# Pads spread over SyncE's row-load rounds, biases moved ahead of the pads, and the read-back summed in eight pieces by two engines

### Which function is being tuned?

```python
def _L0_ffn_ref(x, g1, g2, W1, b1, W2, b2):     # x: (16, 128, 128)
    ...
    c1 = ...   # softmax weights of the best 2 of 8 groups
    c2 = ...   # softmax weights of the best 2 of 8 experts in each group
    h = jax.nn.relu(jnp.einsum('td,gdeh->tgeh', xt, W1) + b1)   # 128 -> 256
    y = jnp.einsum('tgeh,gehd->tged', h, W2) + b2               # 256 -> 128
    group_out = jnp.einsum('tged,tge->tgd', y, c2)
    out = jnp.einsum('tgd,tg->td', group_out, c1)
    return out.reshape(B, S, d)
...
h = h + _L0_ffn_ref(_layernorm(h, axis=-1), ...)
```

### Which lines change?

Four things change. The pads of the first 32 experts are issued by SyncE early, as before; the other 32 leave ScalarE's queue and are issued by SyncE inside its rounds 1 and 2 of row loads, one pad after each row, and rounds 1 to 3 are unrolled and each waits for its own experts' pads. TensorE, ScalarE and VectorE load their registers before the biases instead of after them; ScalarE's copies for the biases no longer stand behind pads, and VectorE adds the biases ahead of part of its zeroing. TensorE's warming matmuls ahead of the first tile (`SPINS`) go from 14 to 10. And the outputs are read back, summed and stored in eight pieces of two batches each, pieces 1 and 4 summed by GpSimd.

```diff
-    WARM, SPINS = 5, 14
+    WARM, SPINS = 5, 10
...
-    BY_SP = 4
-    PADS_EARLY = 3
+    PADS_EARLY = 4
     LATE = 9
+    BACK, BY_POOL = 2, (1, 4)
...
@@ SyncE
+            def pad_regs_in(k):
+                sp.load(pad_regs, pad_at[0:1, k * PR:(k + 1) * PR])
+
+            def pad(k, r):
+                row = sp.snap(pad_regs[r], min_val=0, max_val=NE * REGION - P)
+                sp.dma_start(x_rows[bass.ds(row, P), :], pad_rows[:]).then_inc(s(f"padded{k // 2}"), 16)
+
             sp.wait_ge(s("table_ready"), 1)
-            for k in range(BY_SP):
-                sp.load(pad_regs, pad_at[0:1, k * PR:(k + 1) * PR])
+            for k in range(PADS_EARLY):
+                pad_regs_in(k)
                 for r in range(PR):
-                    row = sp.snap(pad_regs[r], min_val=0, max_val=NE * REGION - P)
-                    sp.dma_start(x_rows[bass.ds(row, P), :], pad_rows[:]).then_inc(
-                        s("padded_first" if k < 2 else "padded_rest"), 16)
+                    pad(k, r)
...
-            sp.wait_ge(s("padded_first"), 16 * (5 + 2 * PR))
+            sp.wait_ge(s("padded_first"), 16 * 5)
+            sp.wait_ge(s("padded0"), 16 * 2 * PR)
...
-            sp.wait_ge(s("padded_rest"), 16 * (NE - 2 * PR))
-            with sp.Fori(1, NT // RING) as it:
+            rounds = NE // RING
+            for it in range(1, rounds):
+
+                sp.load(row_regs, tab_r[0:1, it * RING:(it + 1) * RING])
+                sp.wait_ge(s(f"padded{it}"), 16 * 2 * PR)
+                for r in range(RING):
+                    rows_in(it, r)
+                    k = PADS_EARLY + 2 * (it - 1) + r // PR
+                    if k < NE // PR:
+                        if r % PR == 0:
+                            pad_regs_in(k)
+                        pad(k, r % PR)
+            with sp.Fori(rounds, NT // RING) as it:
...
-            for c in range(NCH):
-                sp.dma_start(y_in[:, c, :].rearrange("p (q n) -> p q n", q=CH),
-                             y_rows[c * CH * P * PICKS:(c + 1) * CH * P * PICKS, :].rearrange(
-                                 "(q p j) d -> p q (j d)", j=PICKS, q=CH)).then_inc(s(f"y_in{c}"), 16)
+            for c in range(B // BACK):
+                sp.dma_start(y_in[:, c, :].rearrange("p (q n) -> p q n", q=BACK),
+                             y_rows[c * BACK * P * PICKS:(c + 1) * BACK * P * PICKS, :].rearrange(
+                                 "(q p j) d -> p q (j d)", j=PICKS, q=BACK)).then_inc(s(f"y_in{c}"), 16)
...
@@ GpSimd
+            pool.wait_ge(s("bias_added"), NCH)
+            for i, c in enumerate(BY_POOL):
+                pool.wait_ge(s(f"y_in{c}"), 16)
+                picks = y_in[:, c, :].rearrange("p (q j d) -> p q j d", q=BACK, j=PICKS)
+                hc = h[:, c * BACK:(c + 1) * BACK, :]
+                for j in range(PICKS):
+                    if j:
+                        pool.wait_ge(s("summed_pool"), PICKS * i + j)
+                    nc.gpsimd.tensor_tensor(hc, hc, picks[:, :, j, :], ALU.add).then_inc(s("summed_pool"), 1)
...
@@ TensorE: moved from behind the biases to ahead of them
+            regs = [pe.alloc_register(f"expert_p{r}") for r in range(EXPERT_WORDS)]
+            pe.wait_ge(s("table_ready"), TABLES)
+            pe.load(regs, tab_e[0:1, :])
             combine_turned(0)
...
@@ ScalarE
-            def pads(k):
-                lo = (BY_SP + k) * PR
-                act.load(regs[0:PR], pad_at[0:1, lo:lo + PR])
-                for r in range(PR):
-                    row = act.snap(regs[r], min_val=0, max_val=NE * REGION - P)
-                    act.dma_start(x_rows[bass.ds(row, P), :], pad_rows[:]).then_inc(s("padded_rest"), 16)
-
-            for k in range(PADS_EARLY):
-                pads(k)
+            act.wait_ge(s("table_ready"), TABLES)
+            act.load(regs, tab_e[0:1, :])
             for c in range(NCH):
                 combT_copy(c)
-            for k in range(PADS_EARLY, NE // PR - BY_SP):
-                pads(k)
...
-            for c in range(NCH):
-                act.wait_ge(s("summed"), c + 1)
-                act.dma_start(out[c * CH:(c + 1) * CH].rearrange("q p d -> p q d"), h[:, c * CH:(c + 1) * CH, :]
-                              ).then_inc(s("stored"), 16)
+            for c in range(B // BACK):
+                if c in BY_POOL:
+                    act.wait_ge(s("summed_pool"), PICKS * (BY_POOL.index(c) + 1))
+                else:
+                    act.wait_ge(s("summed"), len([k for k in range(c + 1) if k not in BY_POOL]))
+                act.dma_start(out[c * BACK:(c + 1) * BACK].rearrange("q p d -> p q d"),
+                              h[:, c * BACK:(c + 1) * BACK, :]).then_inc(s("stored"), 16)
...
@@ VectorE
-            for c in range(NCH):
+            def zeroed(c):
                 lo = c * (NB // NCH)
                 V.memset(y_blocks[:, lo:lo + NB // NCH + (c == NCH - 1), :], 0.0).then_inc(s("blocks_zero"), 1)
-                biases(c)
+
+            regs = [dve.alloc_register(f"block{r}") for r in range(BLOCK_WORDS)]
+            dve.wait_ge(s("table_ready"), TABLES)
+            dve.load(regs[0:32], tab_b[0:1, 0:32])
+            dve.load(regs[32:], tab_b[0:1, 32:BLOCK_WORDS])
+            biases(0)
+            biases(1)
+            zeroed(0)
+            biases(2)
+            zeroed(1)
+            biases(3)
+            zeroed(2)
+            zeroed(3)
...
-            for c in range(NCH):
+            for c in range(B // BACK):
+                if c in BY_POOL:
+                    continue
```

More of the change, by code:

```diff
@@ L227, in tower_kernel @@
         word_b = take([1, BLOCK_WORDS])
-        y_in = experts[:].rearrange("p e w -> p (e w)")[:, 0:N * PICKS].rearrange("p (c n) -> p c n", c=NCH)
+        y_in = experts[:].rearrange("p e w -> p (e w)")[:, 0:N * PICKS].rearrange("p (c n) -> p c n", c=B // BACK)
         xfT = sb("xfT", [P, CH, P])
@@ L888, in task_down @@
                 ins.then_inc(s("y_ps"), 1)
-            regs = [pe.alloc_register(f"expert_p{r}") for r in range(EXPERT_WORDS)]
-            pe.wait_ge(s("table_ready"), TABLES)
             pe.wait_ge(s("experts_in"), 16 * 2 * -(-(NE - LATE) // E))
             pe.wait_ge(s("bias_added"), NCH)
-            pe.load(regs, tab_e[0:1, :])
             pe.wait_ge(s("nearly_sent"), 1)
@@ L1123, in combT_copy @@
                 nc.scalar.copy(combT[:, c % 2, :], scores[0:NE, 2 * (c % 2), :]).then_inc(s("combT"), 1)
-            act.wait_ge(s("table_ready"), 1)
             regs = [act.alloc_register(f"expert{r}") for r in range(EXPERT_WORDS)]
-            def pads(k):
-                lo = (BY_SP + k) * PR
-                act.load(regs[0:PR], pad_at[0:1, lo:lo + PR])
-                for r in range(PR):
-                    row = act.snap(regs[r], min_val=0, max_val=NE * REGION - P)
-                    act.dma_start(x_rows[bass.ds(row, P), :], pad_rows[:]).then_inc(s("padded_rest"), 16)
-            for k in range(PADS_EARLY):
-                pads(k)
+            act.wait_ge(s("table_ready"), TABLES)
+            act.load(regs, tab_e[0:1, :])
             for c in range(NCH):
                 combT_copy(c)
-            for k in range(PADS_EARLY, NE // PR - BY_SP):
-                pads(k)
-            act.wait_ge(s("table_ready"), TABLES)
             act.wait_ge(s("experts_in"), 16 * 2 * -(-(NE - LATE) // E))
@@ L1162, in relu @@
                                      bias=w_now[:, t % W_BUFS, FF:FF + 1]).then_inc(s("hT0"), 1)
-            act.load(regs, tab_e[0:1, :])
             for t in range(AHEAD):
@@ L1173, in _ @@
                     w1_copy(t + AHEAD)
-            for c in range(NCH):
-                act.wait_ge(s("summed"), c + 1)
-                act.dma_start(out[c * CH:(c + 1) * CH].rearrange("q p d -> p q d"), h[:, c * CH:(c + 1) * CH, :]
-                              ).then_inc(s("stored"), 16)
-            act.wait_ge(s("stored"), 16 * NCH)
+            for c in range(B // BACK):
[5 more added lines that the diff above has]
+                              h[:, c * BACK:(c + 1) * BACK, :]).then_inc(s("stored"), 16)
+            act.wait_ge(s("stored"), 16 * (B // BACK))
         @block.vector
@@ L1616, in summed_up @@
                                        ALU.add).then_inc(s("y_summed"), 1)
-            regs = [dve.alloc_register(f"block{r}") for r in range(BLOCK_WORDS)]
-            dve.wait_ge(s("table_ready"), TABLES)
             dve.wait_ge(s("blocks_zero"), NCH)
-            dve.load(regs[0:32], tab_b[0:1, 0:32])
-            dve.load(regs[32:], tab_b[0:1, 32:BLOCK_WORDS])
             xT_copy(0)
@@ L1640, in _ @@
                 fin.start()
-                picks = y_in[:, c, :].rearrange("p (q j d) -> p q j d", q=CH, j=PICKS)
-                hc = h[:, c * CH:(c + 1) * CH, :]
+                picks = y_in[:, c, :].rearrange("p (q j d) -> p q j d", q=BACK, j=PICKS)
+                hc = h[:, c * BACK:(c + 1) * BACK, :]
                 for j in range(PICKS):
```

### What does the profiler show before the change?

The page is one execution under the profiler, slowest core; times in us unless marked ns, Lnnn a source line. Parts: engine busy times, 40 slices in busy tenths (PEclk is TensorE's granted clock), DMA queues, the critical chain, the costliest instruction groups (busy, mean ns, idle before and its releaser), DMA issues.

```text
span 356.4 us, 10606 instructions
## 1 busy us (share of the span) xinstructions
PE 272.5 (76%) x2494; PEld 226.6 (64%) x2494; DVE 267.2 (75%) x1019; ACT 176.8 (50%) x492; POOL 179.0 (50%) x323
## 2 busy tenths in 40 slices
PE   4897889899899771412194999999999999999400
PEld 1664556666676550301081799999999999999400
DVE  5776352579989969787662599998899889898456
ACT  2344644477767554310011466676777776666100
POOL 7014430210477577777740166445776767777300
PEclk9698878999999785555555999999999999999855
DMA  3799999930011111119998754333443343431196
GB/s 59 144 353 354 349 350 292 243 73 2 3 55 56 32 53 53 54 53 203 192 170 189 203 151 118 96 92 88 103 107 101 97 103 99 101 100 40 32 370 210
DMA packets 64432, 49.41 MB, mean 139 GB/s; under 512 B 7482, under 2 KB 60281, under 8 KB 64377
## 3 DMA queue, kind: packets, MB, share of 16 engines
q1 hardware_dynamic: 53386, 36.96, 40.5%
q0 software_dynamic: 4096, 8.53, 7.7%
q10 hardware_dynamic: 6894, 3.29, 4.3%
HBM read 30.46 MB, written 18.29 MB: 137 GB/s over the span
## 4 chain that ended last, share of the span: by engine, by line
PE 63%; DVE 18%; issue 5%; ACTq 5%; ACT 4%; DMA 3%; POOL 1%; DVEq 0%; SPq 0%; POOLq 0%
PE scores L877 9%; PE routed L886 8%; PE context L886 7%; PE turned L877 4%; PE projected L877 4%; PE scores L870 4%; PE scores L687 3%; PE scores L704 3%; DVE h L1644 3%; ACTq L1133 3%; ACTq L1130 2%; PE context L721 2%; PE scores L707 2%; PE scores L858 2%; PE projected L658 2%
## 5 line engine op out<-in xcount | busy, mean ns | idle before, releaser
L534 POOL DMA_INDIRECT dispatched_rows<-experts,pick_row x64 | 64.0, 999 | 24.8 <-issue 17.6
L566 POOL DMA_INDIRECT expert_outputs<-stage_area,block_rows_i x64 | 64.1, 1002 | 18.6 <-POOL block_rows_i L564 17.5
L1161 ACT ACTIVATE stage_area<-scores,stage_area 128x128 f32<-128x128 f32 x128 | 47.0, 368 | 46.3 <-PE scores L877 40.9
L1155 ACT COPY stage_area<-experts 128x258 f32 x128 | 51.6, 405 | 3.4 <-issue 2.1
L877 PE MATMUL scores<-stage_area 128*128 128x128 f32 x256 | 52.3, 286 | 0.5 <-DVE stage_area L1597 0.4
L877 PEld LDWEIGHTS scores<-stage_area 128*128 128x128 f32 x256 | 40.3, 197 | 2.7 <-DVE stage_area L1597 2.6
L1597 DVE COPY stage_area<-scores 128x128 f32<-128x128 f32 x128 | 35.8, 280 | 7.9 <-PE scores L870 7.8
L886 PE MATMUL routed<-experts,stage_area 128*128 x256 | 39.4, 276 | 0.4 <-ACT stage_area L1161 0.4
L886 PE MATMUL context<-experts,stage_area 128*128 x256 | 39.4, 276 | 0.1
L1302 DVE TENSOR_REDUCE stage_area<-scores 128x4 f32<-128x512 f32 x32 | 21.6, 683 | 21.1 <-PE scores L687 21.0
L870 PE MATMUL scores<-ident,stage_area 128*128 128x128 f32 x128 | 34.9, 273 | 0.0
(11 more groups left out here) (274 smaller groups left out, 593.7 us busy)
## 6 DMA issues: line engine op xcount, KB each, us to landing
experts<-in_L_ffn_W_dram SPq DMA_DIRECT2D x12, 1024.0 KB, 11.9
stage_area<-dispatched_rows SPq DMA_DIRECT2D x128, 66.0 KB
dispatched_rows<-pad_rows SPq DMA_DIRECT2D x4, 1056.0 KB
experts<-expert_outputs SPq DMA_DIRECT2D x4, 1024.0 KB, 9.0
experts<-in_L_ffn_W_dram SPq DMA_DIRECT2D x18, 128.0 KB
dispatched_rows<-pad_rows SPq DMA_DIRECT2D x33, 66.0 KB
dispatched_rows<-pad_rows ACTq DMA_DIRECT2D x32, 66.0 KB
experts<-in_L_ffn_W_dram SPq DMA_DIRECT2D x2, 896.0 KB, 11.2
```

Of the source, the lines that this page charges most:

```text
L534: nc.gpsimd.indirect_dma_start(x_rows, bass.IndirectOffsetOnAxis(ap=pick_row[:, c % 2, q, j:j + 1], axis=0), payload[:, c % 2, q, j, :], N ...
L566: nc.gpsimd.indirect_dma_start(y_rows, bass.IndirectOffsetOnAxis(ap=block_rows_i[:, b:b + 1], axis=0), y_blocks[:, b, :], None).then_inc(s ...
L1155: nc.scalar.copy(w_now[:, t % W_BUFS, :], experts[:, bass.ds(e, 1), 0:FF + FC].squeeze(1)).then_inc(s("w1_now"), 1)
L1161: nc.scalar.activation(hT_t[:, t % 2, 0, :], h_bank[0][t % 2][:, 0:128], ACT.Relu, bias=w_now[:, t % W_BUFS, FF:FF + 1]).then_inc(s("hT0"), 1)
```

### How fast was the old version?

| | |
|---|---|
| profiled execution | 358.19 us |
| span of the profile | 356.4 us |
| PE busy | 272.5 us (76%) |
| DVE busy | 267.2 us (75%) |
| ACT busy | 176.8 us (50%) |
| POOL busy | 179.0 us (50%) |
| chain that ended last | PE 63%, DVE 18%, issue 5%, ACTq 5%, ACT 4%, DMA 3% |
| L877, PE, matmuls of the first layer into `scores` | x256, 52.3 us, 286 ns each |
| L1644, DVE, sums at the end | 3% of the chain |
| L1133 and L1130, ACTq, pads and the load of their addresses | 3% and 2% of the chain |

### Faster or slower?

The kernel now needs 2.9% more time.

The changed kernel took 367.75 us (median of 4 runs, 366.93 to 370.96) against 358.02 us for the kernel before (356.4 to 359.58): ratio 1.0289, 95% interval 1.0203 to 1.0375, so 2.9% slower. The profiled execution took 370.96 us with a span of 369.2 us; it is the slowest of the four, so its rows show a difference of 12.8 us where the medians show 9.7.

What follows compares the result with a forecast made beforehand. Two clocks were taken to run: SyncE's issue of row loads and pads, then the read-back and sums after the last tile. 356.9 + 8 - 3.5 = 361.4, lowered to 360.5 us for a cheaper register load; range 352 to 367.

Steps and rivals of the forecast that it cites:

- the rounds: SyncE's rounds 1 and 2, row loads with 32 pads between: 49 us of issues, expert stage ending about 8 us later.
- the end: Read-back and sums after the last tile: eighths, two of eight on GpSimd, and a halved last store gain 3.5 us.
- The early start: TensorE's first tile: starts near 190 us instead of 197.5, 7 us gained, then spent waiting for tiles 17 to 48.
- a cheaper register load: SyncE's register loads, put at 2.2 us each in the rounds: cheaper ones pull the sum from 361.4 to 360.5 us.

### Why was the prediction wrong: the rounds right in kind and too small, the end with the wrong sign?

The prediction was 360.5 us, range 352 to 367, slower the likeliest. The kernel took 367.75 us: slower as forecast, outside the range. Two terms of the sum failed. The end was put down as a gain of 3.5 us and brought none, and SyncE's slower rounds were put at 8 us and cost 10 to 11.

**The main cause, as forecast.** The changed kernel is slower because SyncE issues 32 zero-row writes (the pads) between the loads of the tiles' rows, in its rounds 1 and 2 of 16 tiles each, and needs 1.6 us per tile where TensorE needs 1.05. In the profile TensorE waits 12.4 us for rows there, and the stage of 128 tiles takes 156.6 us instead of 137.1. With the 32 pads issued by ScalarE again and all else of the change kept, the stage took 137.4 us and the kernel 355.08 us against 357.06 before. With 16 pads in the rounds it took 146.0 us.

**The early start: right, and then some.** The step said that TensorE would begin its tiles about 7 us earlier, near 190 us. It began at 189.9 instead of 197.3, though the zero-row writes, ahead of which nothing had been changed, started 1.2 us later in that run (160.71 against 159.52). The gain is real where rows are there to use it: with the 32 pads back on ScalarE the tiles started at 193.2, and the kernel ended 2 us sooner than before.

**The rounds: right in kind, too small.** The step took the issues of both rounds for 49 us and had the first tile behind them summed near 260 us, against 252 before, so 8 us lost. Measured: the issues took 51.4 us (206.68 to 258.05), that tile was summed by 263.9 us against 251.7 before, and the stage ended 12.05 us later (334.42 to 346.47). If the 1.2 us by which that run's pads started later are taken off, 10.9 us belong to the change; with the old read-back put back and all else of the change kept, the cost was 10.3 us by medians (367.4 against 357.06). The terms: a row with its pad took 1.18 us, not 1.13. The register loads were cheaper than the 2.2 us assumed for each of six: the four of eight pad addresses took 1.66 to 1.73 us, the two of 16 row numbers 1.0 to 1.1. Against that, SyncE waited 1.5 us in all for pads to land before rounds 2 and 3. And two issues took 1.30 and 1.70 us instead of 0.34, which the prediction did not count; the trace before has such ones too, 1.02 us at 229.69 and 1.20 us at 250.81, where SyncE's lead hid them. Behind the rounds, the first tile of round 3 was summed 5.8 us after its issue (258.05 to 263.87), and not 5.

**The end: this term had the wrong sign, and it was the larger miss.** The step said that reading back in eighths and GpSimd's help would bring 3.5 us, since the last arrival and not the summing would set the end. From the last tile's sum to the end of the span it took 22.7 us instead of 22.0. The summing did set it: from its second piece on VectorE added without a pause, 356.10 to 366.91 us, and the last store was issued at once behind it. The new end alone, put on the kernel before, made it 0.5% slower (359.02 against 357.06 us). The read-back does start VectorE 2 us sooner, 3.75 us after the issue instead of 5.76, and the smaller last store ends 2.3 us after the last add instead of 2.7, but the summing between takes 3.2 us longer. Three things were missed, each seen in a trace. Half-sized adds cost 0.425 us against 0.69, so two of them cost 0.16 us more than one whole: with all eight pieces on VectorE the summing took 13.8 us instead of 11.2. While GpSimd adds, VectorE's adds stretch: 1.63 us for one that takes 0.69 alone. And VectorE must wait when it is faster than the read: 1.22 us for its second piece here, 2.54 us with four pieces of which GpSimd took one. The traces size the last two. In the changed kernel the 24 adds kept VectorE busy for 12.5 us; without GpSimd 32 of them took 13.0, so 24 would take 9.7, and the stretching cost 2.8 us against 1.2 for the wait. With four pieces 12 whole adds were busy for 10.1 us where 16 took 10.8 without GpSimd, so 12 would take 8.1: 2.0 us against 2.5.

The Trainium skill, VectorE: DVE Perf Modes, section "The TRN2 errata — SBUF-src ops pay a fixed extra latency per instruction", has a measured fixed term of about 150 cycles per VectorE instruction and a clock of 0.96 GHz; an estimate from these figures is 0.156 us. The trace agrees: two adds of half size less one whole leave one such term, 2 x 0.425 - 0.691 = 0.159 us. The Trainium skill, SBUF — State Buffer, section "Who interferes with whom", says that a `tensor_tensor` of VectorE with both inputs in SBUF contends with GpSimd's reads, that the shared ports are an exclusive lock, and that the order of issue decides who waits. The traces agree in that adds of 0.69 us became up to 1.63 us beside GpSimd's of 1.25 to 1.79 us; which of the two issued first was not followed add by add.

**The sum.** By medians the change cost 9.7 us (367.75 against 358.02), or 10.9 against the 356.9 us that the prediction started from; its terms made +8 and -3.5, and took off another 0.9 for a cheaper register load. Had the end been put at zero and the rounds at the measured 10.9, the sum would have been 357 + 11 = 368. The register load was cheaper, as allowed for, but the long issues and the waits for landed pads took that back.

### What carries over to other kernels?

A queue that feeds a pipeline has a pace of its own: count its issues per tile (here 0.34 us each, 0.53 to 0.65 from one to the next, 1.7 us for each load of eight addresses into registers, 1.0 for one of 16 row numbers) and compare it with the tile before putting anything more into it. An earlier start of the consumer is worth only as much as the feeder's lead allows. Splitting a sum over smaller pieces and a second engine pays only if its fixed costs, the arrival of the data and the slower adds beside the other engine are all in the bill; in this kernel neither eight pieces nor GpSimd's help, alone or together, brought the end forward.

### What was not expected of the hardware?

- The issue of one DMA by SyncE, 0.34 us as a rule, took 1.30 us once in round 1 and 1.70 us once in round 2 of the changed kernel. The kernel before has issues of 1.02 and 1.20 us in its rounds as well. What held them was not tried.
- A load of eight addresses into SyncE's registers took 2.0 us ahead of the tiles and 1.66 to 1.73 us in the rounds, and SyncE issued nothing in that time. A load of 16 row numbers took only 0.97 to 1.08 us, and the trace of the kernel before shows that already (0.97 to 1.02 us). Why the shorter one takes longer was not tried.
- VectorE's adds beside GpSimd's stretched from 0.691 to as much as 1.633 us, with neither engine waiting for the other's data.
- Twice in the rounds TensorE's granted clock fell to the lower of its two levels, 1.2 GHz instead of 2.4, where in the kernel before it was 1.00 from 198 us to the last tile. Both times TensorE had stood idle twice shortly before: 1.84 and 1.45 us ahead of 211.57, 1.05 and 1.75 us ahead of 237.05. A transpose then took up to 0.48 us instead of 0.27, and a tile 1.98 us (211.57 to 213.55) instead of 1.03. The longest single wait, 2.15 us ahead of 249.52, was not followed by such a fall. The two stretches (columns as above, the clock is third from the end):

```profile
212.00:214.00 2.00, 2.00 (x12) 2.00 (x11) 0.89 (x4) 0.69 (x2) 0.42 (x1) 0.50 0.57 159
239.00:241.00 2.00, 2.00 (x11) 2.00 (x11) 0.98 (x4) 0.76 (x2) 0.00 (x0) 0.50 0.55 119
```
